# Maxima of the second self attention by half groups beside the projection, with fewer and earlier loads

**Trace summary.** One profiled execution on the slowest core, in us unless ns is written; L12 is line 12 of the kernel. 1 busy time (PEld: TensorE's weight loads), 2 busy tenths in 40 slices (PEclk: granted clock), 3 DMA queues, 4 the chain that ended last, 5 costly groups with the idle time before them and its releaser, 6 DMA issues. The chain is left out here.

```text
span 2590.6 us, 37471 instructions
## 1 busy us (share of the span) xinstructions
PE 2200.3 (85%) x12727; PEld 1308.8 (51%) x12729; DVE 1301.5 (50%) x2745; ACT 1096.7 (42%) x1963; POOL 653.2 (25%) x583
## 2 busy tenths in 40 slices
PE   5899999981967989999998599995968999777786
PEld 3333333351853433333334499993247999632554
DVE  5655555256035487888863310004561440255885
ACT  4434444430322643666675344442533444325111
POOL 1238888831421051000000132220002222120111
PEclk9999999995987988999999699997878999879898
DMA  2000000011630044233220865642046656400000
GB/s 66 5 1 10 14 13 14 22 51 62 208 119 1 1 159 58 34 53 48 34 35 6 278 200 196 197 156 88 1 164 244 199 199 197 132 13 1 1 1 33
DMA packets 142963, 214.42 MB, mean 83 GB/s; under 512 B 40928, under 2 KB 98972, under 8 KB 142828
## 3 DMA queue, kind: packets, MB, share of 16 engines
q1 hardware_dynamic: 132556, 186.10, 25.3%
q0 software_dynamic: 9696, 26.49, 2.7%
q10 hardware_dynamic: 576, 0.07, 0.0%
HBM read 182.00 MB, written 30.15 MB: 82 GB/s over the span
## 5 line engine op out<-in xcount | busy, mean ns | idle before, releaser
L2016 DVE TENSOR_REDUCE heads_part_max<-heads_shared_ps 128x1 f32<-128x512 f32 x512 | 319.2, 684 | 66.6 <-PE heads_shared_ps L1824 65.6
L2955 PE MATMUL experts_up_ps<-experts_rowT,experts_w 128*128 128x128 f32 x2864 | 343.0, 278 | 0.0
L2955 PEld LDWEIGHTS experts_up_ps<-experts_rowT,experts_w 128*128 128x128 f32 x2864 | 334.9, 195 | 0.3
L1976 ACT ACTIVATE heads_probs<-heads_score_ps 128x1024 f32<-128x1024 f32 x256 | 260.3, 1025 | 116.6 <-PE heads_score_ps L1852 104.4
L3119 DVE TENSOR_TENSOR experts_y<-experts_down_ps,experts_b_now 128x256 f32<-128x256 f32 x78 | 33.1, 425 | 491.1 <-PE experts_down_ps L2965 491.0
L1331 POOL TENSOR_TENSOR core_xT<-core_xT,heads_probs 128x1024 f32<-128x1024 f32 (+1 forms) x112 | 263.9, 2357 | 24.8 <-ACT heads_probs L1504 11.1
L3023 ACT ACTIVATE experts_hT<-experts_up_ps,experts_b_now 128x128 f32<-128x128 f32 x624 | 222.6, 368 | 48.2 <-PE experts_up_ps L2955 11.6
L1543 DVE TENSOR_REDUCE heads_part_max<-heads_shared_ps 128x1 f32<-128x512 f32 x256 | 164.5, 686 | 146.4 <-PE heads_shared_ps L1373 146.3
L2904 POOL DMA_INDIRECT y_dram<-experts_y,experts_index x101 | 102.0, 1010 | 456.3 <-DVE experts_y L3119 409.5
L1504 ACT ACTIVATE heads_probs<-heads_score_ps 128x1024 f32<-128x1024 f32 x128 | 131.1, 1024 | 177.5 <-PE heads_score_ps L1400 177.5
L2965 PE MATMUL experts_down_ps<-moe_w,experts_hT 128*128 x808 | 184.5, 379 | 0.0
(11 more groups left out here) (573 smaller groups left out, 3483.3 us busy)
## 6 DMA issues: line engine op xcount, KB each, us to landing
experts_w<-in_L_ffn_W SPq DMA_DIRECT2D x39, 1024.0 KB, 5.1
experts_w<-in_L_ffn_w SPq DMA_DIRECT2D x39, 1024.0 KB, 5.2
experts_w<-in_L_ffn_W SPq DMA_DIRECT2D x23, 512.0 KB, 4.1
experts_w<-y_dram SPq DMA_DIRECT2D x20, 512.0 KB, 6.9
experts_b_now<-in_L_ffn_b SPq DMA_DIRECT2D x78, 128.0 KB, 3.0
heads_q<-l_queries SPq DMA_DIRECT2D x64, 128.0 KB, 6.9
heads_k<-l_keys SPq DMA_DIRECT2D x64, 128.0 KB, 7.8
l1f_w<-in_L_ffn_W SPq DMA_DIRECT2D x8, 1024.0 KB, 10.9
```

The lines of the kernel that those rows point to most:

```text
L1976: act.activation(probs[:, t % SLOTS_OF_PROBS, i, :, :], score_ps[:, i, :, :], ACT.Exp, scale=SC).then_inc(exp_done, 1)
L2016: dve.tensor_reduce(part_max[:, g % 2, 2 * tile + i, s, x:x + 1], bank, AX.X, ALU.max).then_inc(shared_read, 1)
L2955: done = pe.matmul(up_ps[:, f % 4, 0:SLOT], w1_sb[:, u, c, f * P:(f + 1) * P], rowT[:, u % 2, c, :], start=(c == 0), stop=(c == DC - 1))
```

**Timings so far.**

- time, median of 3 runs (lowest to highest): 2582.76 us (2581.14 to 2583.24)
- the profiled execution's own time: 2592.33 us
- its span: 2590.6 us
- TensorE busy (matmul): 2200.3 us, 85%
- VectorE busy: 1301.5 us, 50%
- ScalarE busy: 1096.7 us, 42%
- GpSimd busy: 653.2 us, 25%
- reductions of the touched stage (L2016): 512, 684 ns each, 319.2 us busy
- exponentials of the touched stage (L1976): 256, 1025 ns each, 260.3 us busy

**Computes.**

```
h = _layernorm(x, ln1_g, ln1_b)
qkv = h @ w_qkv + b_qkv
q, k, v = jnp.split(qkv, 3, axis=-1)        # each to (B=2, H=16, S=1024, DK=16)
scores = jnp.einsum('bqhd,bkhd->bhqk', q, k) / np.sqrt(DK)
attn = jax.nn.softmax(scores, axis=-1)
o = jnp.einsum('bhqk,bkhd->bqhd', attn, v).reshape(B, S, D)
x = x + o @ w_o + b_o
```

**Patch.**

- The unit of the maxima is half a group (512 queries, 32 banks) instead of a group (64 banks). 48 banks, not 80, are taken ahead of the steps. `max_parts`, `max_rows` and the transfers into them go by halves as well, so there are 16 turns and 64 transfers instead of 8 and 32, each half as large.
- High and low parts of a head lie side by side in DRAM, and a group is read in 10 transfers instead of 16. The first group's are issued after the stores of unit 7, the second group's after those of unit 15.
- From unit 4 on both narrow copies are made by ScalarE; VectorE made one of them.
- The filler products (`keep_running`) ahead of the steps and in the first two steps are gone.
- A step's order was: narrow, narrow, score, narrow, narrow, score, turned items, value. It is now: narrow, score, narrow, score, value, narrow, narrow, turned items.

```diff
--- before.py
+++ after.py
...
-    PEAKS = BT * HALVES * QUAD
-    AHEAD = PEAKS + 16
+    PARTS = GROUPS * HALVES
+    PT = BT // HALVES
+    PEAKS = PT * HALVES * QUAD
+    AHEAD = PEAKS + PEAKS // 2
...
-    for m in range(GROUPS * PEAKS):
-        g, s, x, i, tile = m // PEAKS, m % PEAKS // 8, m % 8 // 4, m % 4 // 2, m % 2
-        work_at[-1 if m < AHEAD else (m - AHEAD) // 4].append((PEAK, g, s, x, i, tile))
-    for g in range(GROUPS):
-        if g:
-            work_at[PER * (g - 1) + PER - (AHEAD - PEAKS) // 4].append((TURN, g))
+    for m in range(PARTS * PEAKS):
+        part, s, x, i, tile = m // PEAKS, m % PEAKS // 8, m % 8 // 4, m % 4 // 2, m % 2
+        work_at[-1 if m < AHEAD else (m - AHEAD) // 4].append((PEAK, part, s, x, i, tile))
+    for part in range(PARTS):
+        if part:
+            work_at[BT * part - (AHEAD - PEAKS) // 4].append((TURN, part))
         else:
             work_at[-1].insert(PEAKS + 4, (TURN, 0))
-    for part in range(GROUPS * HALVES):
+    for part in range(PARTS):
         work_at[min(BT * (part + 1) + 2, STEPS)].append((FOLD, part))
...
+    scalar_by = [0]
+    for j in range(UNITS):
+        scalar_by.append(scalar_by[-1] + (1 if j < FIRST_UNITS else 2))
...
-        max_rows = st.sb("max_rows", [P, 2, TILES, S], F32R)
+        max_rows = st.sb("max_rows", [P, 2, 2, 512], F32R)
...
-        part_max = st.sb("part_max", [P, 2, QUAD, BT, HALVES])
-        minus_max = st.sb("minus_max", [P, QUAD * BT])
-        max_parts = st.sb("max_parts", [QUAD * BT, 2, P], F32R)
+        part_max = st.sb("part_max", [P, 2, QUAD, PT, HALVES])
+        minus_max = st.sb("minus_max", [P, QUAD * PT])
+        max_parts = st.sb("max_parts", [QUAD * PT, 2, P], F32R)
...
-        BEFORE, EARLY = 10, 2
...
+            def load(g):
+                u = g % 2
+                if g >= 2:
+                    sp.wait_ge(score_done, 2 * PER * (g - 1))
+                for tile in range(TILES):
+                    of = head_of(g, 0, tile)
+                    both_q = q_dram[of:of + 2].rearrange("i l w s -> (l w) i s")
+                    both_k = k_dram[of:of + 2].rearrange("i l w s -> (l w) i s")
+                    row = SIDE * tile
+                    for dst, at, src in ((k, row, both_k), (q, row, both_q),
+                                         (k, row + 32, both_k[HD16:2 * HD16]), (k, row + 48, both_k[0:HD16]),
+                                         (q, row + 32, both_q)):
+                        sp.dma_start(dst[at:at + src.shape[0], u, :, :].bitcast(F32), src).then_inc(loaded[u], 16)
+
+            def load_max(part):
+                u = part % 2
+                sp.wait_ge(max_ready, part + 1)
+                if part >= 2:
+                    sp.wait_ge(score_done, 2 * BT * (part - 1))
+                for tile in range(TILES):
+                    for n in range(2):
+                        row = SIDE * tile + n
+                        sp.dma_start(max_rows[row:row + 1, u, :, :].rearrange("o i s -> o (i s)").bitcast(F32),
+                                     max_parts[2 * PT * tile:2 * PT * (tile + 1), n, :].bitcast(F32)
+                                     ).then_inc(max_loaded[u], 16)
+
             for j, (c, m) in enumerate(units):
                 dst = q_dram if c < DC else k_dram
                 b, x = m // (QB // B), (m % (QB // B)) * 512
                 n0 = b * H16 + (c % DC) * GH
                 for part, (src, ready, sent) in enumerate(((high, high_done, high_out), (low, low_done, low_out))):
                     sp.wait_ge(ready, j + 1)
-                    sp.dma_start(dst[part, n0:n0 + GH, :, x:x + 512].rearrange("h w s -> (h w) s"),
-                                 src[:, j % 2, :].bitcast(F32)).then_inc(sent[j % 2], 16)
+                    sp.dma_start(dst[n0:n0 + GH, part, :, x:x + 512], src[:, j % 2, :].bitcast(F32)
+                                 ).then_inc(sent[j % 2], 16)
+                if j == 2 * FIRST_UNITS - 1:
+                    for u in range(2):
+                        sp.wait_ge(high_out[u], 16 * FIRST_UNITS // 2)
+                        sp.wait_ge(low_out[u], 16 * FIRST_UNITS // 2)
+                    load(0)
+            load(1)
             for u in range(2):
                 sp.wait_ge(high_out[u], 16 * UNITS // 2)
                 sp.wait_ge(low_out[u], 16 * UNITS // 2)
-
-            def load(g):
-                u = g % 2
-                if g >= 2:
-                    sp.wait_ge(score_done, 2 * PER * (g - 1))
-                for n, (q_part, k_part) in enumerate(((0, 0), (0, 1), (1, 0), (1, 1))):
-                    for dst, src, part in ((q, q_dram, q_part), (k, k_dram, k_part)):
-                        for tile in range(TILES):
-                            row, of = SIDE * tile + n * HD16, head_of(g, 0, tile)
-                            sp.dma_start(dst[row:row + HD16, u, :, :].bitcast(F32),
-                                         src[part, of:of + 2, :, :].rearrange("i w s -> w i s")
-                                         ).then_inc(loaded[u], 16)
-
-            def load_max(g):
-                u = g % 2
-                sp.wait_ge(max_ready, g + 1)
-                for tile in range(TILES):
-                    for part in range(2):
-                        row = SIDE * tile + part
-                        sp.dma_start(max_rows[row:row + 1, u, :, :].rearrange("o i s -> o (i s)").bitcast(F32),
-                                     max_parts[2 * BT * tile:2 * BT * (tile + 1), part, :].bitcast(F32)
-                                     ).then_inc(max_loaded[u], 16)
-
-            load(0)
-            load(1)
-            load_max(0)
-            for g in range(1, GROUPS):
-                if g >= 2:
-                    load(g)
-                load_max(g)
-
-        LOADS, MAX_LOADS = 16, 4
+            for part in range(PARTS):
+                load_max(part)
+                if part and part % 2 == 0 and part // 2 + 1 < GROUPS:
+                    load(part // 2 + 1)
+
+        LOADS, MAX_LOADS = 10, 4
...
-                    _, g, s, x, i, tile = item
-                    b, c, y = place(g)
+                    _, part, s, x, i, tile = item
+                    b, c, y = place(part // HALVES)
                     rows = slice(SIDE * tile, SIDE * (tile + 1))
-                    at = b * S + s * P
...
+                part = t // BT
                 if t % PER == 0 and i == 0:
                     pe.wait_ge(loaded[u], 16 * LOADS * (g // 2 + 1))
-                    pe.wait_ge(max_loaded[u], 16 * MAX_LOADS * (g // 2 + 1))
+                if t % BT == 0 and i == 0:
+                    pe.wait_ge(max_loaded[part % 2], 16 * MAX_LOADS * (part // 2 + 1))
                 if t:
                     pe.wait_ge(exp_done, 2 * (t - 1) + i + 1)
                 for tile in range(TILES):
                     of = slice(SIDE * tile, SIDE * (tile + 1))
-                    pe.matmul(score_ps[:, i, tile, :], ones2[of, :], max_rows[of, u, i, half * 512:(half + 1) * 512],
+                    pe.matmul(score_ps[:, i, tile, :], ones2[of, :], max_rows[of, part % 2, i, :],
...
-            def keep_running(times):
-
-                for _ in range(times):
-                    pe.matmul(sums_ps[:], q_narrow[:, 0, 0, 0:P], q_narrow[:, 0, 0, 0:512], start=True,
-                              stop=True).then_inc(rested, 1)
 
...
                 if j == FIRST_UNITS:
                     pe.wait_ge(narrow_vector, FIRST_UNITS)
-                    pe.wait_ge(narrow_scalar, FIRST_UNITS)
+                    pe.wait_ge(narrow_scalar, scalar_by[FIRST_UNITS])
                 for item in beside.get(j, ()):
                     share(item)
-            pe.wait_ge(narrow_vector, UNITS)
-            pe.wait_ge(narrow_scalar, UNITS)
+            pe.wait_ge(narrow_scalar, scalar_by[UNITS])
             for item in first:
                 share(item)
-            keep_running(BEFORE)
             pe.wait_ge(ones_done, 2)
             pe.wait_ge(bank_read, UNITS + NT)
             pe.wait_ge(v_biased, NT)
             for t in range(STEPS):
                 peaks = [item for item in work_at[t] if item[0] == PEAK]
-                early = t < EARLY
                 for i in range(2):
-                    for item in peaks[2 * i:2 * i + 2]:
+                    for item in peaks[i:i + 1]:
                         share(item)
-                        if early:
-                            keep_running(1)
                     score(t, i)
+                if t:
+                    value(t - 1)
+                for item in peaks[2:]:
+                    share(item)
                 for item in work_at[t]:
                     if item[0] != PEAK:
                         share(item)
-                if t == 1:
-                    pe.wait_ge(rested, BEFORE + EARLY * QUAD)
-                if t:
-                    value(t - 1)
             value(STEPS - 1)
...
```

(61 more changed lines are left out.)

**Forecast.** It took 25 us of narrow products at VectorE's pace ahead of the second self attention's steps as the time to remove. Start 17, narrow products -5, turns -4, order 0: 8 us gained, so 2575 us, range 2559 to 2589.

**After the run.** Run time went up by 0.71%.

The changed kernel took 2600.31 us (median of four runs, 2597.77 to 2607.32) against 2583.00 us of the kernel before beside it (2581.14 to 2585.42): ratio 1.0071, 95% interval 1.0049 to 1.0092. It is slower by about 17 us. Its profiled execution took 2607.32 us, with a span of 2605.6 us against 2590.6.

A forecast was written before the change was run, and what follows sets the result against it.

The forecast's parts named there:

- The stretch of narrow products ahead of the steps goes, up to 25 us: End of the second self attention's first half: 48 maxima fit beside the projection, so up to 25 us of narrow products go.
- The early load blocks the stores and costs about 10 us of projection: Projection: the 2 MB first load, 17 us on the stores' queue, delays stores and VectorE's copies; estimated stall 10 us.
- The steps start 15 us earlier, plus 2 us of filler: Start of the steps in the second self attention: 15 us earlier, plus 2 us of filler products gone, 17 us gained.
- the late first maxima: Ahead of the steps: the first maxima are queued behind the second load; no separate size given.
- The filler term: First steps: filler products gone, 2 us gained.
- VectorE, relieved of twelve products, gives 4 us back in the projection: Projection: VectorE, busy 42.6 of 47 us, loses twelve products, taking 4 us off the 10 us stall.
- Eight more steps with narrow products cost 5 us: Steps: eight more carry narrow products, at 3.1 us a step against 2.4 us without; 5 us lost.
- Eight more turns cost 4 us: Steps: eight more turns of maxima, 4 us lost.
- The new order is nearly even, 0 to 3 us gained: Steps: removes VectorE's 0.38 us wait but splits a narrow pair and puts two behind waiting value products; 0 to 3 us gained.
- its rival: Stall and late maxima take nearly all the start's gain, copy wait costs 0.5 us in sixteen steps: 2592 us; slower given 0.17.

**Why the prediction was wrong.**

The forecast was 2575 us, 8 us faster, with a range from 2559 to 2589. The measured 2600.31 us is above that range and 17 us slower than before. The main cause is that each store of queries and keys to DRAM, in its new form, moves its bytes at half the rate; the second cause, nearly as large, is the new order of a step. In the kernel before the change, the new layout with its store form alone made it slower by a ratio of 1.0057 (medians 2599.3 against 2587.9 us), and the steps began 14.1 us later. In the changed kernel, layout, stores and the sixteen loads put back let the steps begin 9.2 us earlier, and the order put back made them 8.5 us shorter. With both put back, while half groups, the early load and ScalarE's copies stayed and the filler stayed out, the kernel was 0.29% faster than before (2581.8 against 2588.3 us; interval 0.07 to 0.51%).

- **The stretch of narrow products ahead of the steps goes, up to 25 us.** Right. From the start of the projection's last value product to the first score product 26.3 us passed before and 2.0 after.
- **The early load blocks the stores and costs about 10 us of projection.** Right as a mechanism and in size: one gap of 11.3 us in VectorE's work, and with the stores' old form 10.9 us. With the load moved back behind the last stores the gap went and the projection was 9.4 us shorter, but TensorE then waited 11.4 us for the first maxima, which lay behind both loads, so the early load is worth having.
- **The steps start 15 us earlier, plus 2 us of filler.** This is the step that failed. The steps started 5.0 us earlier, counted from the first projection product. The forecast has no term for the stores themselves, only for what they wait for: it put the cost of their new form at nothing, where the folded dimension of 128 rows became 8 x 16. The share of the DMA engines while storing fell from 0.9 to 0.5 and the peak from 389 to some 200 GB/s, and the projection took 17.2 us more, not the 6 (10 less 4) that the forecast had. With no load among the stores it still took 7.8 us more. With layout, stores and loads put back the steps started 14.2 us earlier than before the change, close to the 15 forecast. Part of that nearness is luck: the 4 us that VectorE was to give back didn't come (next point), and the late first maxima, which must fill the gap between 25 - 10 + 4 = 19 and the 15, didn't come either (the first score product followed the last value product of the projection by 2.3 us). The filler term was 1.4 us, not 2: from the first score product to the first value product of the steps 4.8 us passed for 6.2.
- **VectorE, relieved of twelve products, gives 4 us back in the projection.** Not seen. In the changed kernel GpSimd waited 30.3 us for stores, and VectorE's 42.6 busy us in 47 fell to 29.4 without anything ending earlier. With the old stores and the early load the projection took 49.2 us, 10.2 more than the 39.0 before the change: the gap of 10.9 us less 0.7.
- **Eight more steps with narrow products cost 5 us.** Right: with the old order put back, eight steps with them take 25.0 us, and eight without took 19.4 before the change, so 5.6 us. (The forecast's own rates, 3.1 and 2.4 us a step, also give 5.6 to 6 for eight.)
- **Eight more turns cost 4 us.** The forecast gave no row for it. It was too much for the old order, where a turn makes its step 0.2 us longer, so 2 us for eight. In the new order a turn makes it 0.6 us longer, 4.8 us for eight, so the number came near only because the order made each turn dearer.
- **The new order is nearly even, 0 to 3 us gained.** Wrong in sign, and the second reason for the miss. It cost 8.5 us: with only the order put back, the steps took 391.1 us instead of 399.6. The plain step, on which the forecast looked, didn't change at all: 2.95 us in both orders. What was lost came in two special steps of every eight: the step in which TensorE turns the maxima went from 3.17 to 3.55 us, and the one that waits for ScalarE's copy of the sums from 3.55 to 3.77. With only the turned items moved back ahead of the value products the steps gained 2.2 us; the place of the narrow products accounts for the rest. The forecast had named the copy's step as a risk and priced it at 0.5 us in its rival; it was 0.2, and it didn't foresee the turn's step.

The sum in the stage, from the traces: 5.0 us gained up to the first score product, 14.4 us lost in the steps, 9.4 us lost in all. With stores, loads and order as before, the stage gained 8.4 us, in a kernel that was measured. Of the 17 us by the clock, the stage shows 9.4 in one trace; the interval of the ratio begins at 12.7 us. The rest of that trace's excess lies in stages that the change doesn't touch. Each of the variants came out by the clock within its interval of what its stage showed; why the changed kernel lies above is open. One thing may be part of it: the four executions of the kernel before beside it had a median of 2583.0 us, and the 20 and 15 beside the variants 2587.9 and 2588.3; against these the changed kernel is 12 us slower. It wasn't timed again beside them, so this isn't shown.

Why the plain step has one length in both orders is only argued, from the waits: a narrow product waits for the bank of the one three places before it, and between two such waits lie, in both orders, one reduction and its hand-over (about 1.2 us), a pair of score products (0.8 us) and the value products (1.0 us), about the 2.95 us of the step. Neither TensorE nor VectorE is full in it; VectorE works 2.48 us of it. Whether a fourth bank would shorten it wasn't tried.

**What to carry to other kernels.**

When a tensor's layout is changed to merge its loads, write down for every transfer of both directions what its slowest dimension becomes: nothing on the path waited for the loads that went from sixteen to ten here (with sixteen put back the steps began at once as well), and stores of 8 x 16 rows instead of 128 cost 14 us in the kernel before and about 9 in the changed one. In these profiles it looked like a DMA share that sits at 0.5 while stores run and never rises. When the order of a periodic step is changed, price the special steps (a turn, a copy, a fold) each by itself, since a plain step can keep its length to a hundredth while one step in eight loses 0.4 us and another 0.2. And where a change bundles several parts, a forecast of the main one can be right while the bundle loses.

**What the runs showed of the hardware.**

- A store of 256 KB from 128 partitions to DRAM ran at a DMA share of 0.9 and up to 389 GB/s with the destination as 128 rows, and at 0.5 and up to 200 GB/s with it as 8 x 16 rows (in the layout that goes with that form).
- Loads into 16 partitions each kept the DMA engines at a share of about 1.0 and moved only 129 GB/s before the change. With the DRAM layout changed and the same sixteen loads it was 132 GB/s, and with that layout and the ten larger loads, of which six go into 32 partitions, 169 GB/s. So a full share isn't a full rate, and here the form of the loads made the difference and not the layout. Windows of the three kernels (the kernel before; the layout and stores changed alone; the change with its first load moved back), share and GB/s last:

```profile
970.00:985.00 15.00, 14.21 (x57) 7.31 (x55) 11.09 (x18) 3.85 (x10) 7.60 (x11) 1.00 1.06 129
985.00:1005.00 20.00, 18.80 (x63) 8.05 (x62) 16.09 (x27) 3.79 (x10) 7.40 (x11) 0.88 0.98 132
985.00:1005.00 20.00, 11.92 (x50) 6.38 (x48) 10.25 (x18) 3.45 (x9) 6.74 (x10) 0.90 1.03 169
```

- While TensorE ran narrow products that waited for VectorE, the granted clock was 0.59 over 25 us before the change. With value products in that place, and then the steps, it was the upper level (1.00), and the steps began at 1.00 without filler products ahead of them. Where TensorE stood still for 11.4 us ahead of the steps, with the first load moved back, it was 0.78 over the 21 us from 1009 us.
